# Turning the normalised attention output in float32 and splitting it out of PSUM

### What does this kernel compute?

```python
xn = layernorm(x)                                  # float32, no gain
q, k, v = (einsum('ntc,hdc->nhtd', xn, w) for w in (w_q, w_k, w_v))
a = softmax(where(causal, -inf, einsum('nhtd,nhsd->nhts', q, k) / 8))
y = einsum('nhts,nhsd->nthd', a, v).reshape(n, t, 1024)
s = xn @ Win + bin_
g = einsum('btmh,mh->btm', relu(s[..., None] * W1 + b1), W2) + b2
out = x + y @ w_o + (g @ Wout + bout)
```

### Which lines change?

The normalised output y32 is turned by TensorE in float32 (four transposes, not eight). ScalarE rounds the turned tile out of PSUM into the high half of yT, and VectorE subtracts that from the same bank into the low half. The tiles y_hi and y_lo, ScalarE's and GpSimd's steps on them at place 1 and three semaphores go; ScalarE's new step is part of job Y, at place 3. VectorE's normalisation no longer waits for y_lo.

```diff
--- before.py
+++ after.py
@@ -89,7 +89,7 @@
     APPROX_READ = [("K", 1), ("K", 2), ("V", 1)]
     APPROX_MADE = [("K", 2), ("K", 3), ("V", 1)]
     EPILOGUE = [("Y", PAIRS - 1), ("O", -1), ("R", 0)]
-    WITH_HI = "QKVX"
+    WITH_HI = "QKVXY"
 
     def listing(first, last):
         return [j for s in range(PAIRS) for c in range(CH) for j in jobs_of(s, c, first, last)]
@@ -128,8 +128,10 @@
         return rows
 
     def numbered_epilogue():
-        k0 = job_base(NB - 1, False) + len(listing(False, True))
-        return [(kind, which, k0 + k, 0, (k0 + k) % 2) for k, (kind, which) in enumerate(EPILOGUE)]
+        own = listing(False, True)
+        k0 = job_base(NB - 1, False) + len(own)
+        h0 = hi_base(NB - 1, False) + sum(kind in WITH_HI for kind, _ in own)
+        return [(kind, which, k0 + k, h0, (k0 + k) % 2) for k, (kind, which) in enumerate(EPILOGUE)]
 
     def o_before(base, last):
 
@@ -207,8 +209,6 @@
         p_lo = sb("p_lo", [P, 2, CH * 512], f16)
         rden = sb("rden", [P, 2, TT], f32)
         y32 = sb("y32", [P, 2, TT, P], f32)
-        y_hi = sb("y_hi", [P, 2, TT, P], f16)
-        y_lo = sb("y_lo", [P, 2, TT, P], f16)
         yT = sb("yT", [P, PAIRS, 2, T], f16)
         fs = sb("fs", [P, HALF], f32)
         ft = sb("ft", [P, HALF], f32)
@@ -254,9 +254,6 @@
         pv_done = sem("pv_done")
         rden_done = sem("rden_done")
         y32_done = sem("y32_done")
-        y_hi_done = sem("y_hi_done")
-        y_lo_done = sem("y_lo_done")
-        yt_done = sem("yt_done")
         ffn_step = sem("ffn_step")
         pool_on = sem("pool_on")
         sp_on = sem("sp_on")
@@ -396,13 +393,6 @@
                 pool.tensor_tensor(p_lo[:, p % 2, s], p32[:, p % 2, s], p_hi[:, p % 2, s], ALU.subtract).then_inc(p_lo_pool, 1)
 
 
-            def y_low(g, p):
-                b = p % 2
-                pool.wait_ge(y_hi_done, g + 1)
-                pool.sem_inc(pool_on, 1)
-                pool.tensor_tensor(y_lo[:, b], y32[:, b], y_hi[:, b], ALU.subtract).then_inc(y_lo_done, 1)
-
-
             def ffn(n, u):
                 k = FFN_STEPS * n + 2 * u - 1
                 pool.wait_ge(relu_done, INNER * n + u + 1)
@@ -436,13 +426,8 @@
                                 pool.wait_ge(job_done, at["O", -1] + 1)
                                 pool.sem_inc(pool_on, 1)
                             ffn(n, u)
-                        if c == 1 and not (first and slot == 0):
-                            y_low(PAIRS * n + slot - 1, slot - 1)
-
-            def epilogue():
-                y_low(PAIRS * NB - 1, PAIRS - 1)
-
-            batches(pool, prologue, body, epilogue)
+
+            batches(pool, prologue, body, lambda: None)
 
         @block.scalar
         def _(act):
@@ -464,6 +449,8 @@
                 act.wait_ge(job_done, k + 1)
                 if kind == "X":
                     nc.scalar.activation(xT_hi[:, :], src[:, :], ACT.Copy).then_inc(hi_done, 1)
+                elif kind == "Y":
+                    nc.scalar.activation(yT[:, which % PAIRS, 0, :], src[:, :], ACT.Copy).then_inc(hi_done, 1)
                 elif kind == "V":
                     q, half = (which // 2) % QUADS, which % 2
 
@@ -491,13 +478,6 @@
                     act.wait_ge(pv_done, 2 * (g - 1))
                 nc.scalar.activation(p_hi[:, p % 2, c * 512:(c + 1) * 512], p32[:, p % 2, c * 512:(c + 1) * 512],
                                      ACT.Copy).then_inc(p_hi_done, 1)
-
-
-            def y_high(g, p):
-                act.wait_ge(y32_done, 2 * g + 2)
-                if positive(2 * g - 3):
-                    act.wait_ge(yt_done, g - 1)
-                nc.scalar.activation(y_hi[:, p % 2], y32[:, p % 2], ACT.Copy).then_inc(y_hi_done, 1)
 
 
             def hidden(n, u, s_read):
@@ -546,14 +526,16 @@
                             exp(g, p, c)
                         for job in table[slot, c]:
                             high(n, *job)
-                        if c == 1 and not (first and slot == 0):
-                            y_high(g - 2, p)
                         for u in ffn_at(slot, c):
                             hidden(n, u, at["F", 0] + 1 if u == 0 else None)
                     if run:
                         p_high(g, p, CH - 1)
 
-            batches(act, prologue, body, lambda: y_high(PAIRS * NB - 1, 1))
+            def epilogue():
+                for job in numbered_epilogue():
+                    high(NB - 1, *job)
+
+            batches(act, prologue, body, epilogue)
 
         @block.vector
         def _(dve):
@@ -615,7 +597,7 @@
                     V.scalar_tensor_tensor(qk[:, b, lo, :], src[:, :], 1 / WS, qk[:, b, hi, :],
                                            ALU.mult, ALU.subtract).then_inc(job_read, 1)
                 elif kind == "Y":
-                    V.tensor_copy(yT[:, which % PAIRS, :, :].rearrange("p a t -> p (a t)"), src[:, :].bitcast(f16)).then_inc(job_read, 1)
+                    V.tensor_tensor(yT[:, which % PAIRS, 1, :], src[:, :], yT[:, which % PAIRS, 0, :], ALU.subtract).then_inc(job_read, 1)
                 elif kind == "F":
 
                     if positive(n):
@@ -668,8 +650,6 @@
             def y_norm(g, p, h):
                 src, b = y_bank[h][:, 0:TT * VW].rearrange("p (i d) -> p i d", d=VW), p % 2
                 dve.wait_ge(pv_done, 2 * g + h + 1)
-                if positive(g - 1):
-                    dve.wait_ge(y_lo_done, g - 1)
                 V.reciprocal(rden[:, h, :], src[:, :, D]).then_inc(rden_done, 1)
                 dve.wait_ge(rden_done, 2 * g + h + 1)
                 V.tensor_tensor(y32[:, b, :, h * D:(h + 1) * D], src[:, :, 0:D],
@@ -775,14 +755,9 @@
                         last = three(dst[half * M:(half + 1) * M, 0:HALF], win_hi[:, :], win_lo[:, :], xT_hi[:, t], xT_lo[:, t], True, True)
                 elif kind == "Y":
                     g = PAIRS * n + which
-                    pe.wait_ge(y_lo_done, g + 1)
-                    d16 = dst[:, :].bitcast(f16)
-                    for a, part in enumerate((y_hi, y_lo)):
-                        for i in range(TT):
-                            at = (a * TT + i) * P
-                            last = nc.tensor.transpose(d16[:, at:at + P], part[:, which % 2, i, :], id16[:, :])
-                        if a == 0:
-                            last.then_inc(yt_done, 1)
+                    pe.wait_ge(y32_done, 2 * g + 2)
+                    for i in range(TT):
+                        last = nc.tensor.transpose(dst[:, i * P:(i + 1) * P], y32[:, which % 2, i, :], id32[:, :])
                 elif kind == "O":
                     pairs = O_PAIRS[which]
                     pe.wait_ge(job_read, y_read)
```

### What did one profiled run look like?

One profiled execution on the slowest core, in us unless ns is written; L12 is line 12 of the kernel. 1 busy time (PEld: TensorE's weight loads), 2 busy tenths in 40 slices (PEclk: granted clock), 3 DMA queues, 4 the chain that ended last, 5 costly groups with the idle time before them and its releaser, 6 DMA issues.

```text
span 723.5 us, 24902 instructions
## 1 busy us (share of the span) xinstructions
PE 649.6 (90%) x8080; PEld 451.6 (62%) x8080; DVE 630.7 (87%) x1437; ACT 566.1 (78%) x1107; POOL 477.5 (66%) x521
## 2 busy tenths in 40 slices
PE   3468999999998999899998999989998999999794
PEld 1135676667665776577766666657765677667562
DVE  5678999989997999889998999979998999998852
ACT  3238898879886897779987799768987799788870
POOL 3003787758874697647876498737976587756982
PEclk9679999999999999999999999999999999999996
DMA  8431333234332332333333243314322342334100
GB/s 236 94 85 45 90 86 84 69 75 104 90 80 57 88 97 65 80 76 83 79 89 83 59 98 89 90 47 104 89 66 71 89 102 67 73 85 103 46 2 15
DMA packets 67607, 58.50 MB, mean 81 GB/s; under 512 B 8608, under 2 KB 67104, under 8 KB 67488
## 3 DMA queue, kind: packets, MB, share of 16 engines
q1 hardware_dynamic: 67488, 56.91, 32.7%
HBM read 4.32 MB, written 2.10 MB: 9 GB/s over the span
## 4 chain that ended last, share of the span: by engine, by line
PE 54%; DVE 14%; SPq 11%; issue 10%; DMA 7%; ACT 2%; POOL 2%; DVEq 1%; POOLq 0%; ACTq 0%
PE job L745 16%; PE score L745 13%; PE approx L745 10%; PE y L745 9%; DMA stack<-qk 7%; SPq L327 3%; PE job L783 3%; SPq L326 3%; DVE mx L644 3%; DVE qk L615 2%; DVE p_lo L666 2%; SPq L328 2%; DVE mx L650 2%; SPq L298 1%; DVE v_lo L609 1%
## 5 line engine op out<-in xcount | busy, mean ns | idle before, releaser
L396 POOL TENSOR_TENSOR p_lo<-p,p_hi 128x512 f16<-128x512 f32 x192 | 232.4, 1217 | 75.9 <-ACT p_hi L492 75.9
L485 ACT ACTIVATE p<-score 128x512 f32<-128x512 f32 x320 | 190.3, 595 | 91.7 <-PE score L745 85.3
L745 PE MATMUL score<-stack 128*128 128x512 f16 (+7 forms) x1024 | 224.3, 303 | 13.4 <-issue 12.9
L492 ACT ACTIVATE p_hi<-p 128x512 f16<-128x512 f32 x320 | 201.0, 628 | 1.1
L403 POOL TENSOR_TENSOR y_lo<-y,y_hi 128x512 f16<-128x512 f32 x64 | 81.9, 1279 | 120.7 <-ACT y_hi L500 120.5
L745 PE MATMUL approx<-stack 128*128 128x512 f16 (+3 forms) x512 | 136.1, 307 | 20.1 <-DMA stack<-qk 17.6
L745 PE MATMUL y<-v_hi,p_hi 128*128 128x65 f16 x1280 | 150.9, 195 | 3.4 <-POOL p_lo L396 1.6
L745 PE MATMUL y<-v_lo,p_hi 128*128 128x64 f16 x1280 | 150.8, 194 | 0.0
L745 PE MATMUL y<-v_hi,p_lo 128*128 128x65 f16 x1280 | 150.5, 194 | 0.0
L745 PEld LDWEIGHTS y<-v_hi,p_hi 128*128 128x128 f16 x1280 | 120.2, 98 | 19.4 <-issue 6.6
L666 DVE TENSOR_TENSOR p_lo<-p,p_hi 128x512 f16<-128x512 f32 x128 | 117.4, 917 | 5.0 <-ACT p_hi L492 5.0
(11 more groups left out here) (85 smaller groups left out, 1249.3 us busy)
## 6 DMA issues: line engine op xcount, KB each, us to landing
stack<-qk SPq DMA_DIRECT2D x384, 128.0 KB, 2.4
xs<-x_dram SPq DMA_DIRECT2D x8, 256.0 KB, 5.7
out_dram<-res SPq DMA_DIRECT2D x8, 256.0 KB, 2.4
stack<-mrow SPq DMA_DIRECT2D x64, 2.0 KB
w_raw<-wqT_dram SPq DMA_DIRECT2D x1, 512.0 KB, 3.7
w_raw<-wkT_dram SPq DMA_DIRECT2D x1, 512.0 KB, 6.1
w_raw<-wvT_dram SPq DMA_DIRECT2D x1, 512.0 KB, 6.9
w_raw<-wo_dram SPq DMA_DIRECT2D x1, 512.0 KB, 8.4
```

Source lines behind the costliest of these rows:

```text
L396: pool.tensor_tensor(p_lo[:, p % 2, s], p32[:, p % 2, s], p_hi[:, p % 2, s], ALU.subtract).then_inc(p_lo_pool, 1)
L485: nc.scalar.activation(p32[:, p % 2, c * 512:(c + 1) * 512], score_bank[(CH * p + c) % 2][:, :], ACT.Exp, scale=SCALE).then_inc(exp_done, 1)
L492: nc.scalar.activation(p_hi[:, p % 2, c * 512:(c + 1) * 512], p32[:, p % 2, c * 512:(c + 1) * 512], ACT.Copy).then_inc(p_hi_done, 1)
L745: return nc.tensor.matmul(o, l, r, start=start, stop=stop)
```

### What were the times without the change?

| | before |
|---|---|
| median of 3 runs | 726.06 us (724.13 to 729.76) |
| span of the profiled execution | 723.5 us |
| mean granted TensorE clock | 0.966 of full speed |
| TensorE busy | 649.6 us, 90% |
| VectorE busy | 630.7 us, 87% |
| ScalarE busy | 566.1 us, 78% |
| GpSimd busy | 477.5 us, 66% |
| TensorE, 250 to 350 us | 94.81 us busy |
| VectorE copy yT<-job (L618) | 64 of 681 ns |
| VectorE subtraction xT_lo<-job,xT_hi (L605) | 8 of 683 ns |
| ScalarE exponentials waiting for TensorE's scores | 85.3 us |
| TensorE's approximate scores waiting for the DMA into stack | 17.6 us |

### What did the forecast say?

TensorE was taken to set the pace, busy 90% of the span at clock 0.97, with the gain in its waits. The terms -2, -1.2 and -1 us sum to -4.2 us: 721.8 us, between 714 and 729.

### Did it help?

New time over old: 1.0137, so slower.

| | before | after |
|---|---|---|
| median (4 runs each) | 726.72 us (724.13 to 729.76) | 736.49 us (733.42 to 739.02) |
| ratio after to before | | 1.0137, 95% interval 1.0096 to 1.0179 |
| span of the profiled execution | 723.5 us | 733.1 us |
| TensorE busy | 649.6 us, 90% | 647.0 us, 88% |
| VectorE busy | 630.7 us | 636.6 us |

What follows compares the result with a forecast made beforehand.

Steps and rivals of the forecast that it cites:

- The step that failed: Per pair: ScalarE's read of y32 (628 ns) goes, a PSUM read (about 605 ns) comes; ScalarE and VectorE carry the same load.
- The wait for the V job's read: TensorE's 6.7 us wait before job Y's transposes: ScalarE's copy leaves the place ahead of the V jobs, 2 us gained.
- The transposes: On TensorE, four in float32 for eight in half precision: -1 to +5 us over 64 pairs, most likely about 0.
- the 4.2 us of the sum: Whole forecast gain: -2 us for the V job's read, -1.2 us in the tail, -1 us from the pair before.
- The tail: TensorE's last transposes waited 3.23 us for y_lo: 0.63 + 1.28 us go, about 0.6 + 0.1 return, 1.2 us gained.
- the pair before it: The pair ahead of the last one, at the kernel's end: about 1 us more gained.
- The strongest other side: Job Y's bank held longer, following maxima and K job later: 0.2 us per pair, 735 us; slower by over 1% had 0.10.

### Why was the prediction wrong?

The prediction was 721.8 us, between 714 and 729, and the measured time is 736.5 us, 1.4% above the kernel before. Its chances gave 0.10 to slower by over 1%, which is what came.

**The main cause.** ScalarE's rounding step of about 0.6 us a pair moved from place 1 of the slot to place 3. With job Y's own step on ScalarE left out, and a rounding of y32 into a tile that nobody reads put in, the kernel took 722.19 us with that at place 1 and 732.3 us with it at place 3, 10.1 us more; without any such step it took 721.25 us. At place 3 the step stands in front of ScalarE's p_hi of chunks 3 and 4 (the high halves of the last two of a pair's five chunks of exponentials) and of the high part of job Q, and they come 0.3 to 0.7 us later.

**The step that failed.** The prediction said that ScalarE and VectorE carry the same load and counted only what the dependences of job Y add or remove. It put the move of ScalarE's step within ScalarE's list at nothing; the runs show 10.1 us for it. It asked how long the step takes and not what stands behind it. The later p_hi starts GpSimd's subtraction for p_lo (the low half) later, and GpSimd's work then lies for longer beside VectorE's small scaling of the row maxima, 171 ns when alone. That grew from 405 ns in the mean before to 618 ns after, and it was 435 ns with the unread step at place 1 and 578 ns with it at place 3. TensorE's load of the turned maxima stood 7.7 us for it before and 10.6 us after. With that one instruction made in a form that isn't stretched, the changed kernel took 728.47 us, 8.0 us less, and the kernel before 721.63 us, some 4.5 us less, so this way carries roughly three to four tenths of the loss, with a wide error. What the rest goes through was not isolated. VectorE's own p_lo beside GpSimd is no ready answer: both its chunks together fell from 117.4 us to 108.8 us with the change, though with the unread step it was some 3 us more at place 3 than at place 1.

**The wait for the V job's read.** Job Y shares its bank with an earlier V job and waits for VectorE's read of it. The prediction said: "ScalarE's copy leaves the place just ahead of the V jobs, which should bring that read forward; I count 2 us": the wait grew instead, from 6.7 to 8.5 us at the weight loads. The reason given fails too. With an unread copy of the step still at place 1 this wait was wholly gone, so it didn't take the step's leaving. In ScalarE's list the step stood behind the high part of the place's V job, and where job Y waits for a V job's read, that V job is the one at place 1. What else went from place 1 is GpSimd's subtraction for y_lo: VectorE's p_lo of chunk 0, which stands right ahead of that V job's read, took 1.05 us in the mean before and 0.76 us with the unread step at place 1. That this is what removed the wait is read from the traces and not isolated. In the changed kernel VectorE's pieces ahead of it start 0.2 to 0.4 us later, and the wait is back.

**The transposes.** Four float32 ones against eight in half precision were put at -1 to +5 us, most likely 0 (its own figures, 0.43 to 0.55 us against 0.45 us a pair, give -1.3 to +6.4 us). The likely value held: in one slot four took 0.44 us from the first to the instruction behind them (387.81 to 388.25 us), and eight had taken 0.45 us (383.50 to 383.95 us). With ScalarE's step left out all else gained 3.7 us, and with an unread step at place 1 it gained 2.8 us. That is near the 4.2 us of the sum, but partly by luck: both figures hold 1.2 us at the very end that the changed kernel doesn't have, since VectorE waits for ScalarE there, and the 2 us for the V job's read had a wrong reason.

**The tail.** 1.2 us were forecast. From the end of the last normalisation to the end of VectorE's last step on yT it was 3.61 us (709.84 to 713.45) and is 2.66 us (720.91 to 723.57): 0.95 us. For the pair before it the same stretch fell from 4.42 to 3.02 us, where about 1 us was forecast; how much of that reaches the end of the run wasn't measured.

**The strongest other side.** It said that job Y's bank is held longer and VectorE waits for ScalarE, for 735 us. The time is close, and that is luck, as the reason is not it: the unread step at place 3 has neither and costs nearly the same, 1.2% over the kernel before against 1.4%; and with job Y's chain kept whole but some units of the hidden layer moved from place 3 to place 1 the kernel took 721.29 us, faster than before the change by 0.5% (0.9921 to 0.9979).

**The wait that grew most was no cause.** TensorE's wait for the DMA into stack went from 17.6 to 26.2 us, nearly the size of the loss. It is 31.2 us in the kernel with the unread step at place 1, which is faster than before. So its size doesn't tell what the change costs.

### What carries over to other kernels?

Where engines run fixed lists, a piece that moves costs what stands behind it in the new place: before moving work, list what follows it there and who waits for that, and move something else out if the place is full. Compare the mean duration of each small instruction with its least one; a mean of 405 ns over 171 ns is a sign of contention, and any shift in time can make it worse. To test a place, put in a copy of the step that nobody reads, at one place and at the other: that tells the place from the dependence in two runs.

### What did the runs show of the hardware?

VectorE's scaling of eight row maxima a partition took 171 to 173 ns in the 11 of 64 times that GpSimd was idle beside it in the changed kernel, and up to 1149 ns beside GpSimd. The 44 stretched ones all ended within 0.06 us of the end of a GpSimd instruction. As a TENSOR_REDUCE of the same shape it took 160 to 164 ns each of 64 times, although GpSimd was at work beside it 53 times in that kernel too. VectorE's p_lo (the low half of the exponentials), two SBUF inputs, had a median of 686 ns and took up to 1664 ns before the change.

The Trainium skill, "SBUF — State Buffer", section "Who interferes with whom", says that copies and tensor_scalar in VectorE's modes with two ports, and instructions with two SBUF inputs while GpSimd reads, share a port pair with GpSimd, which the first to start keeps for its whole length, and that tensor_reduce never contends on this chip. The durations here agree for all three: the TENSOR_SCALAR from 171 to 1149 ns, p_lo from about 686 to 1664 ns, the TENSOR_REDUCE at 160 to 164 ns.
